# Bringing the row maxima of causal attention to their places: two narrow copies, or one wide copy and two transfers

## The chip, the cores and the metric

The kernel runs on one core of a Trainium2 chip. The metric is the device time of one execution in microseconds (us); the times are taken from three runs of the kernel before, and the profile is of one more execution. The engines are named PE (TensorE, matrix products), PEld (its weight loads), DVE (VectorE), ACT (ScalarE), POOL (GpSimd) and SP (SyncE, which here issues the transfers).

## The reference

Eight layers stand one behind the other, each added to the residual stream of 2 x 1024 tokens of width 128. The change is in the seventh, a causal softmax attention with 16 heads of 8 channels and rotary positions:

```python
x = x + _L3_attn_ref(_layernorm(x, axis=-1), L3_attn_Wq, ...)

def _L3_attn_ref(x, Wq, bq, Wk, bk, Wv, bv, Wp, bp):
    B, T, C = x.shape                     # 2, 1024, 128
    H = N_HEAD                            # 16
    D = C // H                            # 8
    ...
    q, k, v = (heads(Wq, bq), heads(Wk, bk), heads(Wv, bv))
    cos, sin = _rope_cos_sin(T, D)
    q = _apply_rope(q, cos, sin)
    k = _apply_rope(k, cos, sin)
    att = jnp.einsum('bhqd,bhkd->bhqk', q, k) * (1.0 / np.sqrt(D))
    causal = jnp.tril(jnp.ones((T, T), bool))
    att = jnp.where(causal[None, None], att, NEG_BIG)
    att = jax.nn.softmax(att, axis=-1)
    y = jnp.einsum('bhqk,bhkd->bhqd', att, v)
    y = y.transpose(0, 2, 1, 3).reshape(B, T, C)
    return jnp.einsum('btc,oc->bto', y, Wp) + bp
```

## The kernel before

The stage is `causal_attention` (line 1560 on). There are 2 batches x 16 heads = 32 sequences of 1024 tokens. Two heads make a pair (one in partitions 0 to 63, one in 64 to 127 of the stacks `q_stack` and `k_stack`, bf16), and two pairs make a quad; there are 8 quads, 4 for each batch. A head's channels are split in three bf16 parts, so that bf16 products keep f32 precision.

For every quad the scores are computed twice.

- The first scores (`first`, line 1691 on) have queries in partitions: 24 units a quad, each one a score tile of both heads of a pair with up to 512 keys, in one of two pairs of PSUM banks (`first_ps`), taken in turn. DVE takes their maxima over keys (`maxima`, line 1857) into `cau_tops`. When the quad's last unit is done, DVE combines the maxima and splits them in three bf16 parts (`top3`).
- PE turns these with the identity (`turn_tops`, line 1714): 16 transposes into a bank pair that is read as bf16, 2048 values in each partition. Of each head three rows are wanted, partitions 32 to 34 and 96 to 98.
- DVE copies the rows to the same partitions of `q_stack` (`copy_rows`, line 1868), one copy for each head, 3 partitions by 2048. Their product with constant rows of `k_stack` subtracts the maximum from the second scores.
- The second scores (`second`, line 1733, mask products at line 1738) have keys in partitions, 20 steps a quad. ACT takes their exponential (line 1826), and PE multiplies these with the values (`attend`, line 1751). Sums and values of a quad are turned back (line 1760), divided (lines 1876 and 1881), and for a whole batch turned and projected (lines 1768, 1778 and 1779).

The order is written out in the code and is the same on each engine. First units run 11 units ahead of the quad's second scores. In step x of quad n PE does the second scores of the step, then 0 to 2 first units of a later quad (`per_step`), in step 13 the transposes of quad n + 1's maxima, and then the value products of earlier steps. Position 13 is `rows_at`; the first quad's transposes stand behind unit 25, ahead of all steps.

Everything that goes through the two bank pairs of `first_ps` has a number (`positions`): first units, the turned maxima, the turned sums and the projections. PE's `claim` waits until the item two numbers before has been taken by DVE (semaphore `taken`). For a bank pair of turned maxima it waits also for `second_rows`, which the second copy raises. `second` waits for both at its first step.

SP's program in this stage writes the last parts of the stacks to DRAM and loads those of the second batch (lines 1340 and 1355), and is then done.

Of the kernel before, what the change touches and what calls it, by code (L numbers as in the profile page):

```python
# [8 lines left out]
BF16 = mybir.dt.bfloat16  # L9
# [5 lines left out]
BATCH, SEQ, D = 2, 1024, 128  # L15
# [9 lines left out]
def wait_from(eng, sem, value):  # L25


    if not isinstance(value, int) or value > 0:
        eng.wait_ge(sem, value)
# [1313 lines left out]
def load_rows(sp, scratch, stacks, written, stacked, b):  # L1343

    for k in range(2):
        for half in range(2):
            sp.wait_ge(written[k][half], 16 * len(PRODUCT_RUNS) * (b + 1))
    for part in range(2):
        pairs = slice(b * HEADS // 2 + 4 * part, b * HEADS // 2 + 4 * part + 4)
        for k, stack in enumerate(stacks):  # L1350
            rows = scratch[k][:, :, b * SEQ:(b + 1) * SEQ].rearrange("(h d) r t -> (d r) h t", d=DH)
            for h in range(2):
                heads = rows[:, 8 * part + h:8 * part + 8:2, :]
                for lo, hi, at in ((0, TOP_AT, 0), (TOP_AT, ROWS, TOP_AT + 3)):
                    sp.dma_start(stack[64 * h + at:64 * h + at + hi - lo, pairs, :],
                                 heads[lo:hi]).then_inc(stacked[2 * b + part], 16)
# [196 lines left out]
QUADS = NARROW // 4  # L1553
# [6 lines left out]
def causal_attention(nc, c, q_stack, k_stack, v, raw, w_out, b_out, stacked, parts, pending):  # L1560
# [21 lines left out]
    with ExitStack() as ctx:  # L1582
# [7 lines left out]
        tops = sb("tops", [P, 2, 2, TPB, 2])  # L1590
# [3 lines left out]
        sums = [sb(f"sums{k}", [P, BANK]) for k in range(2)]  # L1594
        inverse = [sb(f"inverse{k}", [P, 4 * 4]) for k in range(2)]
        o, ot = c.xn, c.xt
        first_ps = [c.ps[:, 2 * k:2 * k + 2, :] for k in range(2)]
        second_ps = [c.bank(4 + k) for k in range(3)]
        av_ps = c.bank(7)
# [17 lines left out]
        def top_rows(h):  # L1617
            return slice(64 * h + TOP_AT, 64 * h + TOP_AT + 3)
# [48 lines left out]
            return where  # L1667

        at_item = positions()
        tops_at = {i: item[1] for item, i in at_item.items() if item[0] == "tops"}  # L1670

        @block.sync
        def _(sp):
            scratch, written, split = pending
            for k in range(2):
                sp.wait_ge(split[k], 5 * CHUNKS)
                store_rows(sp, scratch, parts, written, k, CHUNKS - 1)
            load_rows(sp, scratch, (q_stack, k_stack), written, stacked, 1)

        @block.tensor  # L1680
        def _(pe):
            def claim(*item):

                i = at_item[item]
                if i >= 2:
                    pe.wait_ge(taken, i - 1)
                    if i - 2 in tops_at:
                        pe.wait_ge(second_rows, tops_at[i - 2] + 1)
                return first_ps[i % 2]

            def first(u):
# [26 lines left out]
            def second(n, x):  # L1718
                iq, jj, p = second_steps[x]
                gp = 2 * n + p  # L1720
                if x == 0:
                    pe.wait_ge(taken, at_item["tops", n] + 1)
                    pe.wait_ge(second_rows, n + 1)
                unit = 2 * (n * steps + x)
                wait_from(pe, exp_done, unit - 1)
                for s in range(2):
                    j = 2 * jj + s
                    diagonal = jj == iq
                    late = diagonal and s == 1
                    q0 = iq * 2 * P + (P if late else 0)  # L1730
                    at, width = s * 2 * P, P if late else 2 * P
                    for h in range(2):
                        mm = pe.matmul(second_ps[(unit + h) % 3][:, at:at + width], k_stack[rows_of(h), gp, j * P:(j + 1) * P],  # L1733
                                       q_stack[rows_of(h), gp, q0:q0 + width], start=True, stop=not diagonal)
                    if diagonal:
                        for half in range(2):
                            for h in range(2):
                                mm = pe.matmul(second_ps[(unit + h) % 3][:, at:at + P], masks[rows_of(h), 0, half, :],
                                               masks[rows_of(h), 2, half, :], start=False, stop=half == 1)
                mm.then_inc(s2_done, 1)  # L1740
# [104 lines left out]
        @block.vector  # L1845
        def _(dve):
            def serve(*item):

                i = at_item[item]
                dve.wait_ge(given, i + 1)  # L1850
                return first_ps[i % 2]

            def maxima(u):
                n, x = divmod(u, per_quad)
                p, (t, lo, hi) = x // per_pair, first_units[x % per_pair]
                src = serve("first", u)
                dve.tensor_reduce(tops[:, lo // BANK, p, t, :], src[:, :, 0:hi - lo], AX.X, ALU.max).then_inc(taken, 1)  # L1857
                if x == per_quad - 1:
                    dve.wait_ge(taken, at_item["first", u] + 1)
                    dve.tensor_tensor(top[:, :, :, :], tops[:, 0, :, :, :], tops[:, 1, :, :, :], ALU.max).then_inc(top_step, 1)  # L1860
                    dve.wait_ge(top_step, 6 * n + 1)
                    split_in_three(dve, [top3[:, :, :, TOP_AT + k::64] for k in range(3)], top_rest[:, :, :, :],
                                   top[:, :, :, :], top_step, 6 * n + 1)

            def copy_rows(n):
                src = serve("tops", n)
                for h in range(2):
                    dve.tensor_copy(q_stack[top_rows(h), 2 * n:2 * n + 2, :],
                                    src[top_rows(h), :, :].bitcast(BF16)).then_inc(taken if h == 0 else second_rows, 1)

            def norm(n, half):
                src = serve("norm", n, half)[:, 0, :].rearrange("p (t h r) -> p t h r", t=4, h=4)
                inv = inverse[half][:, :].rearrange("p (t h o) -> p t h o", t=4, h=4)
                if n:
                    dve.wait_ge(taken, at_item["norm", n - 1, half] + 1)
                dve.reciprocal(inv, src[:, :, :, DH:DH + 1]).then_inc(inverted, 1)
                dve.wait_ge(inverted, 2 * n + half + 1)
                t0 = n // quads_per_batch * TPB + 4 * half
                head = n % quads_per_batch * 4
                dst = o[:, t0:t0 + 4, head * DH:(head + 4) * DH].rearrange("p t (h d) -> p t h d", d=DH)  # L1880
                dve.tensor_tensor(dst, src[:, :, :, 0:DH], inv.to_broadcast([P, 4, 4, DH]), ALU.mult).then_inc(taken, 1)

            def copy_turned(b, g):
                src = serve("turn", b, g)
                at = b * SEQ + g * BANK
                dve.tensor_copy(ot[:, at:at + BANK], src[:, 0, :]).then_inc(taken, 1)

            def add(b, g):
                src = serve("project", b, g)
                t = b * TPB + g * TPC  # L1890
                x = c.x[:, t:t + TPC, :].rearrange("p t d -> p (t d)")
                dve.tensor_tensor(x, x, src[:, 0, :], ALU.add).then_inc(taken, 1)

            def out(item):
                if item[0] == "turn":
                    copy_turned(*item[1:])
                else:
                    add(*item[1:])

            dve.memset(top3[:, :, :, :], 0.0).then_inc(setup, 1)  # L1900
            dve.memset(tops[:, :, :, :, :], -3e38).then_inc(setup, 1)
            dve.tensor_copy(masks[:, :, :, :].rearrange("p a b i -> p (a b i)"), raw[:, :]).then_inc(setup, 1)
            dve.sem_inc(setup, 1)
            dve.wait_ge(setup, 4)
            for u in range(per_quad + ahead):
                maxima(u)
                if u == per_quad + 1:
                    copy_rows(0)
            for n in range(QUADS):
                for x in range(steps):  # L1910
                    for u in units_of_step(n, x):
                        maxima(u)
                    if tops_of_step(n, x):
                        copy_rows(n + 1)
                    for m, half in norms_of_step(n, x):
                        norm(m, half)
                    for item in out_items(n, x):
                        out(item)
            norm(QUADS - 1, 1)
            for item in last_items:  # L1920
                out(item)
# [1009 lines left out]
```

## Time and profile before

| | |
|---|---|
| timed runs | 2203.42, 2195.53 and 2198.08 us, median 2198.08 us |
| profiled execution | 2198.18 us, its span 2196.3 us, mean granted clock of PE 0.888 |
| busy in the span | PE 1751.9 us (80%), DVE 1449.5 (66%), ACT 1027.5 (47%), POOL 162.3 (7%) |
| the stage, 1680 to 1990 us | PE 260.02 us busy, DVE 217.72, ACT 167.77, clock 0.87 |

The span is the time from the first to the last instruction. A share of busy time is a mean over stages that have different limits, so the stage of the change is read by itself. The granted clock is a share of 2.4 GHz and has two levels, 1.00 (2.4 GHz) and 0.50 (1.2 GHz); a value between is a mean over a stretch. PE's busy time includes products that overlap. "Idle before" names what released an engine after a wait, as far as semaphore events show it.

### The profile page before, as it was taken

The page shows a single profiled execution, that of the slowest core. Times are in us where ns is not written, and L with a number is a line of the kernel's source. Part 1 is how long each engine was busy: PE and PEld are TensorE (multiplying, and loading weights), DVE is VectorE, ACT ScalarE, POOL GpSimd, SP SyncE. Part 2 cuts the span into 40 slices and gives each one's busy share as a digit, 9 for nine tenths or more (in the row PEclk, how much of TensorE's full clock was granted, in tenths as well). Part 3 has the DMA queues.
Part 4 walks back from the last instruction along what each step waited for, and adds up shares of the span by engine and source line. Part 5 has one row for each costly group of instructions (what it writes and reads, how often), then busy time and mean ns, then how long its engine had stood idle before and what let it go on. Part 6 is the DMA issues. An engine that isn't in the chain of part 4 may idle for free. (4 is left out here: it accounts for less than half of the span.)

```text
span 2196.3 us, 43504 instructions
## 1 busy us (share of the span) xinstructions
PE 1751.9 (80%) x17447; PEld 988.3 (45%) x17447; DVE 1449.5 (66%) x2826; ACT 1027.5 (47%) x1899; POOL 162.3 (7%) x143
## 2 busy tenths in 40 slices
PE   4734478998999389985599999999685789886998
PEld 2523334443444256653145555555452344444665
DVE  5477756665666557778988777770338888644666
ACT  3123236664666322232188777778320466572221
POOL 0000000220121120004000000000123000000000
PEclk9666689999999679997599999999796799896999
DMA  1000000000000000017200000000108200000001
GB/s 38 0 0 0 0 28 1 1 2 1 1 1 1 1 15 18 21 34 186 44 2 3 2 2 3 2 2 3 36 9 195 36 2 2 2 2 8 18 21 30
DMA packets 32098, 42.57 MB, mean 19 GB/s; under 512 B 3876, under 2 KB 23608, under 8 KB 31800
## 3 DMA queue, kind: packets, MB, share of 16 engines
q1 hardware_dynamic: 31928, 40.13, 7.4%
q8 instruction: 128, 2.10, 0.4%
q14 instruction: 42, 0.34, 0.1%
HBM read 26.49 MB, written 13.63 MB: 18 GB/s over the span
## 5 line engine op out<-in xcount | busy, mean ns | idle before, releaser
L2523 DVE TENSOR_REDUCE blm_tops<-psum 128x16 f32<-128x1024 f32 x256 | 301.6, 1220 | 50.7 <-PE psum L2289 50.0
L2443 ACT ACTIVATE blm_e<-psum 128x512 f32<-128x512 f32 x512 | 271.3, 602 | 34.8 <-PE psum L2319 34.0
L946 ACT ACTIVATE wide_e<-psum,wide_minus_top 128x1024 f32<-128x1024 f32 x128 | 143.4, 1120 | 135.5 <-DVE wide_minus_top L1031 135.5
L1826 ACT ACTIVATE cau_e<-psum 128x512 f32<-128x512 f32 (+1 forms) x320 | 160.5, 555 | 90.7 <-PE psum L1733 65.5
L1857 DVE TENSOR_REDUCE cau_tops<-psum 128x2 f32<-128x1024 f32 (+1 forms) x192 | 174.1, 952 | 24.1 <-PE psum L1705 12.2
L1031 DVE TENSOR_REDUCE wide_minus_top<-psum 128x1 f32<-128x1024 f32 x128 | 150.8, 1220 | 35.6 <-PE psum L848 35.6
L439 DVE SCALAR_TENSOR_TENSOR x_res<-psum,moe_comb,x_res 128x128 f32<-128x128 f32 x528 | 148.6, 344 | 37.2 <-PE psum L382 35.9
L382 PEld LDWEIGHTS psum<-moe_w,moe_prod 128*128 128x128 f32 x1056 | 138.4, 191 | 62.5 <-issue 62.0
L848 PE MATMUL psum<-wide_kt,wide_qt 64*128 64x512 f32 x512 | 146.8, 650 | 23.3 <-ACT wide_e L946 12.6
L1036 DVE COPY wide_et<-psum 128x512 f32<-128x512 f32 x128 | 88.5, 692 | 113.4 <-PE psum L866 109.4
L392 PE MATMUL psum<-x_norm_t,moe_w 128*128 128x512 f32 x264 | 138.0, 605 | 9.6 <-DMA moe_w<-in_l3f_weights_dram 8.8
L2289 PE MATMUL psum<-blk_k_stack,blk_q_stack 64*128 64x512 bf16 x512 | 106.0, 421 | 45.2 <-DVE blm_tops L2523 30.3
L382 PE MATMUL psum<-moe_w,moe_prod 128*128 128x128 f32 x1056 | 139.3, 275 | 0.0
L2329 PE MATMUL psum<-blm_e,blk_v 128*32 128x256 f32 x2048 | 137.7, 385 | 0.4 <-ACT blm_e L2443 0.3
L2314 PE MATMUL psum<-blk_q_stack,blk_k_stack 64*128 64x256 bf16 x1024 | 129.6, 275 | 9.5 <-ACT blk_ut L2464 4.3
L394 PE MATMUL psum<-x_norm_t,moe_w 128*128 128x512 f32 x264 | 136.6, 599 | 0.0
L2319 PE MATMUL psum<-blk_mask_t,blk_hot 64*128 64x256 bf16 x1024 | 127.8, 271 | 0.0
L866 PEld LDWEIGHTS psum<-identity,wide_e 64*128 64x128 f32 x2048 | 81.4, 142 | 98.9 <-issue 97.9
L882 PE MATMUL psum<-wide_et,wide_v 128*64 128x512 f32 x512 | 123.3, 604 | 0.0
L414 ACT ACTIVATE moe_gated<-psum,moe_w 128x512 f32<-128x512 f32 x68 | 46.7, 687 | 137.6 <-PE psum L392 137.6
L866 PE MATMUL psum<-identity,wide_e 64*128 64x64 f32 x2048 | 90.3, 229 | 18.4 <-ACT wide_outs L962 17.6
L1700 PE MATMUL psum<-rot_k_stack,rot_q_stack 64*128 64x512 bf16 (+3 forms) x384 | 69.2, 367 | 40.2 <-DVE cau_tops L1857 18.8
(350 smaller groups left out, 2846.0 us busy)
## 6 DMA issues: line engine op xcount, KB each, us to landing
moe_w<-in_l1f_weights_dram SPq DMA_DIRECT2D x17, 193.5 KB, 2.4
rows_blk<-blk_ut SPq DMA_DIRECT2D x8, 384.0 KB, 4.8
rows_rot<-rot_parts SPq DMA_DIRECT2D x8, 384.0 KB, 4.7
moe_w<-in_l3f_weights_dram SPq DMA_DIRECT2D x16, 192.0 KB, 2.3
rows_blk<-blk_ut SPq DMA_DIRECT2D x8, 256.0 KB, 4.8
blk_q_stack<-rows_blk SPq DMA_DIRECT2D x8, 256.0 KB, 8.9
blk_k_stack<-rows_blk SPq DMA_DIRECT2D x8, 256.0 KB, 11.5
rows_rot<-rot_parts SPq DMA_DIRECT2D x8, 256.0 KB, 4.7
```

The source lines that it names most:

```text
L382: mm = pe.matmul(y_ps[g % 2][:, j * P:(j + 1) * P], prod[g % 2][:, j * P:(j + 1) * P], w[k][:, 2 * P:3 * P], start=True, stop=True)
L392: pe.matmul(a_ps[g % 2], w[k][:, 0:P], x, start=True, stop=True).then_inc(a_ready, 1)
L439: op = dve.scalar_tensor_tensor(c.x[:, t, :], y_ps[g % 2][:, j * P:(j + 1) * P], comb[:, t, e:e + 1] if isinstance(e, int) else comb[:, t, ...
L848: mm = pe.matmul(score_bank(T, h, half), qt[rows, hp, t * P:(t + 1) * P], kt[rows, hp, half * BANK:(half + 1) * BANK], start=True, stop=True)
L866: mm = pe.transpose(turn_ps[j][:, k * dh:(k + 1) * dh], e[h][rows, k // TPC ^ swap, at:at + P], c.ident[rows, dh * j:dh * j + dh])
L946: act.activation(e[h][:, :, :], score_ps(T, h), ACT.Exp, bias=minus_top[:, T, h:h + 1], accum_out=l[:, T, h:h + 1]).then_inc(exp_ready, 1)
L1031: dve.tensor_reduce(minus_top[:, T, h:h + 1], score_ps(T, h), AX.XY, ALU.max, negate=True).then_inc(top_ready, 1)
L1826: act.activation(out[:, 0:width], second_ps[(unit + h) % 3][:, 0:width], ACT.Exp, scale=SCALE).then_inc(exp_done, 1)
L1857: dve.tensor_reduce(tops[:, lo // BANK, p, t, :], src[:, :, 0:hi - lo], AX.X, ALU.max).then_inc(taken, 1)
L2329: mm = pe.matmul(av_ps[32 * j:32 * j + 32, h * 2 * P:(h + 1) * 2 * P], v_window(n, 2 * p + h, 4 * half + j), e[(16 * n + part) % 3][:, h, ...
L2443: act.activation(out, shared("exp", n, x, h), ACT.Exp, scale=SCALE).then_inc(exp_done, 1)
L2523: dve.tensor_reduce(tops[:, 2 * p:2 * p + 2, t, lo // BLK:(lo + BANK) // BLK], src.rearrange("p h (b j) -> p h b j", j=BLK), AX.X, ALU.max ...
```

## The change

For each quad one DVE copy takes the whole turned bank pair, 128 partitions by 2048 bf16, into `staged`. That is the second half of `x_norm_t` (`c.xt`), which holds nothing in this stage until the second batch is turned. Two transfers from SP then bring the three rows of each head to their place in `q_stack`. The copy raises `taken`, which frees the bank pair and releases SP; each transfer raises `second_rows` by 16. PE no longer waits for `second_rows` when it claims the bank pair, only at a quad's first second scores. DVE waits before a copy until the transfers of the quad before have landed, and before it writes the second batch's turned values until all have.

```diff
+        staged = c.xt[:, SEQ:2 * SEQ].bitcast(BF16).rearrange("p (a i) -> p a i", a=2)
...
             load_rows(sp, scratch, (q_stack, k_stack), written, stacked, 1)
+            for n in range(QUADS):
+                sp.wait_ge(taken, at_item["tops", n] + 1)
+                for h in range(2):
+                    sp.dma_start(out=q_stack[top_rows(h), 2 * n:2 * n + 2, :], in_=staged[top_rows(h), :, :]).then_inc(
+                        second_rows, 16)
...
                 if i >= 2:
                     pe.wait_ge(taken, i - 1)
-                    if i - 2 in tops_at:
-                        pe.wait_ge(second_rows, tops_at[i - 2] + 1)
...
                 if x == 0:
-                    pe.wait_ge(taken, at_item["tops", n] + 1)
-                    pe.wait_ge(second_rows, n + 1)
+                    pe.wait_ge(second_rows, 32 * (n + 1))
...
-            def copy_rows(n):
+            def stage_rows(n):
                 src = serve("tops", n)
-                for h in range(2):
-                    dve.tensor_copy(q_stack[top_rows(h), 2 * n:2 * n + 2, :],
-                                    src[top_rows(h), :, :].bitcast(BF16)).then_inc(taken if h == 0 else second_rows, 1)
+                wait_from(dve, second_rows, 32 * n)
+                dve.tensor_copy(staged, src.bitcast(BF16)).then_inc(taken, 1)
...
                 at = b * SEQ + g * BANK
+                if b:
+                    dve.wait_ge(second_rows, 32 * QUADS)
                 dve.tensor_copy(ot[:, at:at + BANK], src[:, 0, :]).then_inc(taken, 1)
```

On DVE, around a quad's step 13, the order before is this (L1857 are the maxima, L1876 and L1881 divide a finished quad, L1868 are the copies):

```order
L1857 TENSOR_REDUCE cau_tops<-psum 128x2 x2
L1876 RECIPROCAL cau_inverse<-psum 128x16
L1881 TENSOR_TENSOR x_norm<-psum,cau_inverse 128x4x32
L1868 COPY rot_q_stack<-psum 3x2048 x2
L1857 TENSOR_REDUCE cau_tops<-psum 128x2 x17
```

After the change the same place reads so (L1859, L1877, L1882 and L1870 are the same four lines):

```order
L1859 TENSOR_REDUCE cau_tops<-psum 128x2 x2
L1877 RECIPROCAL cau_inverse<-psum 128x16
L1882 TENSOR_TENSOR x_norm<-psum,cau_inverse 128x4x32
L1870 COPY x_norm_t<-psum 128x2048
L1859 TENSOR_REDUCE cau_tops<-psum 128x2 x17
```

The two copies have become one, into `x_norm_t`, at the same place. On SP, the end of the stage's program before (L1355 loads the second batch's stacks, L1582 leaves the stage, L2663 is the next stage's first load):

```order
L1355 DMA rot_q_stack<-rows_rot 16x4x1024
L1355 DMA rot_k_stack<-rows_rot 32x4x1024
L1355 DMA rot_k_stack<-rows_rot 16x4x1024
L1582 UNCONDITIONAL_BRANCH
L131 UNCONDITIONAL_BRANCH
L2663 DMA moe_l3f_gate<-in_l3f_gate_dram 128x8
```

And after:

```order
L1355 DMA rot_q_stack<-rows_rot 16x4x1024
L1355 DMA rot_k_stack<-rows_rot 32x4x1024
L1355 DMA rot_k_stack<-rows_rot 16x4x1024
L1682 DMA rot_q_stack<-x_norm_t 3x2048 x16
L1582 UNCONDITIONAL_BRANCH
L131 UNCONDITIONAL_BRANCH
L2666 DMA moe_l3f_gate<-in_l3f_gate_dram 128x8
```

Sixteen transfers of three rows have come behind the loads, two for each quad. PE's instructions stand in the same order before and after; only their waits differ.

## Rows read from the trace of the kernel before

**Rows 1.** The page's head.

```profile
span 2196.3 us, 43504 instructions
```

**Rows 2.** Windows: stretch, us, busy PE, PEld, DVE, ACT, POOL, PE's clock, DMA.

```profile
1680.00:1728.00 48.00, 28.49 (x242) 13.33 (x244) 39.11 (x50) 5.17 (x9) 0.00 (x0) 0.50 0.69 146
...
1728.00:1732.00 4.00, 3.84 (x56) 2.18 (x52) 3.12 (x4) 1.87 (x6) 0.00 (x0) 0.64 0.00 0
...
1767.00:1798.10 31.10, 27.36 (x444) 14.11 (x442) 26.42 (x37) 20.77 (x42) 0.00 (x0) 1.00 0.01 2
...
1864.00:1884.00 20.00, 18.82 (x124) 11.26 (x123) 6.05 (x14) 3.92 (x8) 0.00 (x0) 0.50 0.00 1
```

**Rows 3.** Waits, 1680 to 1990 us: us in total, times, longest.

```profile
PE psum L1700 <- DVE cau_tops L1857: 18.8, 34, 0.9
...
PE psum L1700 <- DVE rot_q_stack L1868: 6.1, 7, 2.0
```

**Rows 4.** Line 1868: the copies' shortest, median and longest in ns.

```profile
L1868 DVE COPY rot_q_stack<-psum x16: 1217/1224/1231, 1710.4 to 1947.4; 3x2048 bf16<-3x2048 bf16 x16
```

**Rows 5.** Timeline around a steady pair of copies: start, length, engine, line.

```profile
1774.76 2.48 DVE L1868 COPY rot_q_stack<-psum 3x2048 bf16<-3x2048 bf16 x2 [0.74 <-PE psum L1714]
...
1775.22 0.39 PE L1733 MATMUL psum<-rot_q_stack,rot_k_stack 64*128 64x256 bf16 x4
1775.45 0.33 PE L1700 MATMUL psum<-rot_k_stack,rot_q_stack 64*128 64x384 bf16 x2
...
1775.66 2.17 ACT L1826 ACTIVATE cau_e<-psum 128x512 f32<-128x512 f32 x4 [0.81 <-PE psum L1733]
...
1776.31 0.39 PE L1733 MATMUL psum<-rot_q_stack,rot_k_stack 64*128 64x256 bf16 x4
...
1777.27 0.96 DVE L1857 TENSOR_REDUCE cau_tops<-psum 128x2 f32<-128x768 f32 x1
...
1777.39 0.39 PE L1700 MATMUL psum<-rot_k_stack,rot_q_stack 64*128 64x512 bf16 x2 [0.68 <-DVE rot_q_stack L1868]
1777.60 0.29 PE L1705 MATMUL psum<-cau_masks 64*128 64x128 bf16 x4
...
1778.15 2.68 DVE L1857 TENSOR_REDUCE cau_tops<-psum 128x2 f32<-128x1024 f32 x3
...
1778.29 0.39 PE L1700 MATMUL psum<-rot_k_stack,rot_q_stack 64*128 64x512 bf16 x2 [0.40 <-DVE cau_tops L1857]
...
1785.55 0.28 PE L1733 MATMUL psum<-rot_q_stack,rot_k_stack 64*128 64x256 bf16 x2
```

**Rows 6.** Timeline around the first pair, and SP's last loads.

```profile
1700.08 1.84 SPq L1355 DMA_DIRECT2D rot_k_stack<-rows_rot  x4
...
1710.43 2.48 DVE L1868 COPY rot_q_stack<-psum 3x2048 bf16<-3x2048 bf16 x2 [1.38 <-PE psum L1714]
...
1713.05 0.61 PE L1700 MATMUL psum<-rot_k_stack,rot_q_stack 64*128 64x512 bf16 x2 [2.01 <-DVE rot_q_stack L1868]
...
1713.91 1.23 DVE L1857 TENSOR_REDUCE cau_tops<-psum 128x2 f32<-128x1024 f32 x1
...
1720.59 0.42 PE L1733 MATMUL psum<-rot_q_stack,rot_k_stack 64*128 64x256 bf16 x2
```

**Rows 7.** Timeline around the eighth pair.

```profile
1946.19 2.48 DVE L1868 COPY rot_q_stack<-psum 3x2048 bf16<-3x2048 bf16 x2 [0.74 <-PE psum L1714]
...
1953.39 0.28 PE L1733 MATMUL psum<-rot_q_stack,rot_k_stack 64*128 64x256 bf16 x2
```

**Rows 8.** Transfers: number, KB of each, median us from issue to landing.

```profile
moe_w<-in_l3f_weights_dram SPq DMA_DIRECT2D x16, 192.0 KB, 2.3
...
rot_k_stack<-rows_rot SPq DMA_DIRECT2D x8, 128.0 KB, 10.2
```

**Rows 9.** Groups by line and form, 1680 to 1990 us: busy us, mean ns.

```profile
L1857 DVE TENSOR_REDUCE cau_tops<-psum 128x2 f32<-128x1024 f32 x96 | 115.0, 1219 | 12.5 <-PE psum L1700 10.3 <-PE psum L1705 0.8
...
L1857 DVE TENSOR_REDUCE cau_tops<-psum 128x2 f32<-128x512 f32 x32 | 22.0, 686 | 5.8 <-PE psum L1705 5.8
```

More of the change, by code:

```diff
@@ L1669, in causal_attention @@
         at_item = positions()
-        tops_at = {i: item[1] for item, i in at_item.items() if item[0] == "tops"}
         @block.sync
@@ L1907, in _ @@
                 if u == per_quad + 1:
-                    copy_rows(0)
+                    stage_rows(0)
             for n in range(QUADS):
@@ L1913, in _ @@
                     if tops_of_step(n, x):
-                        copy_rows(n + 1)
+                        stage_rows(n + 1)
                     for m, half in norms_of_step(n, x):
```

## The prediction, made before the changed kernel ran

> **What bounds the kernel now.** I read the page's head first: the span is 2196.3 us [rows 1], the profiled execution took 2198.18 us, so 1.9 us lie around the span; the three timed runs have the median 2198.08 us, 0.1 us away, and a gain on the profiled execution is taken off the median unchanged. The change touches one stage, the causal attention, the seventh of eight.
>
> Next come the windows of that stage [rows 2]. The reader is to see three regimes. From 1680 to 1728 us TensorE (PE) runs at the granted clock 0.50, 1.2 GHz, and VectorE (DVE) is busy 39.1 of 48 us. In the steady state one quad takes 31.1 us at clock 1.00 (2.4 GHz): PE 27.4, DVE 26.4, ScalarE (ACT) 20.8 us busy. No engine is full; the three pace one another. From 1864 to 1884 us, around the projection of the first batch, PE is at 0.50 again and fills 18.8 of 20 us.
>
> Third, the waits [rows 3]: at line 1700 PE waited 6.1 us, 7 times, for the two copies of line 1868, at most 2.0 us; so 2.0 once and about 0.68 six times. It also waited 18.8 us for the maxima of line 1857, some of which stand behind the copies on DVE. There are 16 copies of 1.22 us [rows 4], 8 pairs. Seven pairs are waited for; the eighth is not.
>
> Last, the timeline around one pair [rows 5], because a wait of 0.68 us behind a copy of 1.22 us tells that PE gets back less than DVE does. Call the unit whose maxima follow the copies M1 (768 wide), the next units A and B. DVE: the pair 1774.76 to 1777.24, M1 at 1777.27, A at 1778.15. PE: step 14's scores 1775.22, M1's product 1775.45, step 15's scores 1776.31, A 1777.39 (0.68 late, waiting for the pair), B 1778.29 (0.40 late, waiting for M1's maxima).
>
> **The change part by part.**
>
> *One copy instead of two.* It removes 8 copies of 1.22 us, 9.8 us of DVE. The new copy has 128 partitions for 3, but the same 2048 bf16 from PSUM per partition. No row shows it with 128 partitions. From one side, it costs the same 1.22 us; less is excluded, since each partition still passes 2048 elements in that type. From the other side: f32 maxima over 128 partitions cost 686 ns for 512 and 1219 ns for 1024 elements [rows 9], 1.04 ns an element; one element at a time, 2048 would be 1.219 + 1024 x 1.04 ns = 2.29 us. I take 1.22 us, since its row is the same operation, types and elements per partition, and differs only in partitions.
>
> *What comes back at a steady pair.* The copy ends at 1774.76 + 1.22 = 1775.98. M1's product starts at 1775.45 and takes no longer than A's below, 0.55 us, so M1's maxima start at 1776.0 instead of 1777.27 and end at 1776.97, 1.26 us earlier. A cannot move as far: PE does it after step 15's scores, and these at 1776.31 wait for ACT's exponential of step 14 (start 1775.66, four in 2.17 us, so the first ends at 1776.20), which the copy does not touch. After scores PE goes on to the next unit 0.23 us later (1775.22 to 1775.45), so A starts at 1776.54 instead of 1777.39. A's result takes 0.55 us (product from 1777.39, mask products until 1777.89, and 0.05 to reach the next engine, as from step 14's scores, over at 1775.61, to ACT at 1775.66), so its maxima start at 1777.09 instead of 1778.15: 1.06 us earlier, after 0.1 us of new DVE idle. B waits for M1's maxima and comes 1.25 us earlier, so it is not the later one. From there DVE's maxima release PE's next units, and these ACT's; ACT's own four exponentials are over by 1777.83, before the next scores reach it. All that follows depends on these, and nothing from outside enters the loop. So 1.06 us is kept to the next pair. Six pairs are like this, by the 7 waits: 6 x 1.06 = 6.4 us.
>
> *The first pair* [rows 6], at the low clock: the pair ends at 1712.91, A's product, which waited 2.01 us for it, starts at 1713.05 and A's maxima at 1713.91, with M1's maxima and nothing else between. All move by the second copy and its gap, 1.26 us.
>
> *The eighth pair* [rows 7] has no maxima behind it; PE and ACT run on without it: 0.
>
> Sum: 6.4 + 1.26 = 7.6 us.
>
> *Two transfers a quad.* SP issues 16, all behind its loads of the second batch. The second scores of a quad now wait for both landings; behind that wait stands all of PE's stream, and so ACT and DVE. The margin, from the copy's end to the scores that use the rows, already moved by the gain: first quad 1720.59 - 1.26 - 1711.65 = 7.7 us; steady 1785.55 - 1.06 - 1775.98 = 8.5 us; eighth 1953.39 - 1947.41 = 6.0 us. No row shows a transfer from SBUF to SBUF. From below: 192 KB of expert weights land 2.3 us after issue [rows 8]; these are 12 KB. From above: 10.2 us for the 128 KB parts of the K stack, which queue in a burst. The new ones come alone, so I take 2.3 us, plus 0.46 us for the second issue (four issues took 1.84 us [rows 6]) and 0.1 for the wait: 2.9 us, hidden everywhere. For the first quad, the last load is issued by 1701.92 us and at 10.2 us lands by about 1712.1, before the new ones need the queue. If the cover were gone, each us beyond the margin would cost a us in each quad.
>
> The Trainium skill ("DMA: Bandwidth & Descriptors", Why a DMA increments its semaphore by 16 and not by 1) speaks against this part: a transfer is spread over the largest number of engines up to 16 that divides the slowest dimension on both sides, and over the lowest-numbered ones. Three rows would then use three engines, the same three for both transfers. By it the two run one behind the other, an estimate of 2 x 2.3 = 4.6 us in place of 2.9; the sum by either is 7.6 us, as both lie under the smallest margin, but the eighth quad's then keeps only 1.4 us, and late transfers, the rival below, would have a chance of 0.10 for its 0.08. No row here shows a three-row transfer.
>
> *Waits.* PE loses one wait per quad at line 1700's claim. DVE gains one, for the previous quad's transfers, issued a quad (31 us) before; it stands behind the wait for PE's transposes, and behind it are the copy and the maxima. The last turned copies also wait, for transfers that PE's last quad has waited for already. I cost these at 0, since what they wait for is long done; with transfers of 10.7 us that still holds.
>
> **The rivals.**
>
> *PE sets the pace (0.16).* PE is busy 27.4 of 31.1 us, more than DVE. If a shorter DVE only waits later, what returns is PE's recorded wait, 6.1 us: 2192.0 us. For it: the even load. Against: B's wait of 0.40 us also lies behind the pair, and 0.68 + 0.40 = 1.08 is the shift found above.
>
> *The wide copy goes one element at a time (0.05).* 2.29 us for 2.48 leaves 0.19 us a pair, 7 x 0.19 = 1.3: 2196.8 us. Against: the equal row.
>
> *The transfers are late (0.08): slower.* With landings L after the copy's end, the waits are (L - 7.7) + 6 (L - 8.5) + (L - 6.0) = 8 L - 64.7 us. At 10.2 + 0.5 = 10.7 us that is 20.9 us, less 7.6: 2211.4 us. It turns the gain at L = 9.0 us and is slower by over 0.3% from 9.9 us. For it: the loads of the stacks land after 10 us, and no transfer like the new ones has been seen. Against: those come in a burst, and sixteen times the bytes land in 2.3 us.
>
> *The clock (0.14).* PE was at 1.2 GHz for 20 us around the projection [rows 2], 18.8 us of them busy; at 2.4 GHz the same work would be some 9.4 us. The clock rose about 1730 us (0.64 from 1728 to 1732 [rows 2]), once the second scores and value products had begun beside the maxima. The change moves both places by 1 to 6 us against whatever decides it. One such stretch more or less is up to 9.4 us either way: 2181 to 2200 us. Both signs are as likely, and the three runs, 2195.5 to 2203.4, show this much play unchanged.
>
> **How the numbers follow.** Forecast 2198.1 - 7.6 = 2190.5 us, chance 0.57; its own range 2187.5 to 2193.5 us, as the shift of the clock's rise is worth up to 1.3 us and the runs differ by several. A measurement here tells about 0.3%, 6.6 us, from no change: faster is under 2191.5, slower over 2204.7 us. The forecast lies 1 us inside, so of its 0.57 I give 0.48 to faster and 0.09 to the same; of the clock's 0.14, 0.07 faster, 0.06 same, 0.01 slower; PE's pace and the slow copy, 0.21, are the same; late transfers 0.08 slower. Together 0.55, 0.36, 0.09. The range 2185 to 2197 us holds the forecast, PE's pace, the slow copy and most of the clock's cases.
>
> **What would show it.** Right: 8 copies of about 1.22 us; maxima directly behind; steady quads of 30.0 us between copies instead of 31.1; PE waiting almost not at all at A; the maxima of A starting after a short wait for PE; transfers landing in 2 to 5 us; no wait of the quad's first scores on a transfer. Wrong: a copy of over 1.3 us; first scores released by a DMA; or steady quads of 31 us with the copy's share reappearing as DVE idle.

## The result: the time and profile after the change

The median went from 2195.71 us (2193.4 to 2203.42, six runs) to 2187.49 us (2184.31 to 2189.92, six runs). The ratio is 0.9959, its 95% interval 0.9943 to 0.9975: 8.2 us less. A second measurement of the same two kernels, below, gave 0.995. The span went from 2196.3 us [rows 1] to 2185.7 us.

The new copies (line, engine, count, shortest/median/longest ns, first and last start) and who waited for them:

```profile
L1870 DVE COPY x_norm_t<-psum x8: 1224/1225/1225, 1713.5 to 1937.9; 128x2048 bf16<-128x2048 bf16 x8
...
  PEld psum L1703: 0.9, 1
  PE psum L1703: 0.7, 1
```

128 partitions cost 1225 ns where three cost 1224 [rows 4]. The only wait for a copy is one of 0.7 us at the first pair; before there were seven, 6.1 us [rows 3].

The timeline around the same steady pair, which answers to [rows 5] (start, length, engine, line):

```profile
1774.74 1.23 DVE L1870 COPY x_norm_t<-psum 128x2048 bf16<-128x2048 bf16 x1 [0.74 <-PE psum L1717]
...
1775.64 2.17 ACT L1828 ACTIVATE cau_e<-psum 128x512 f32<-128x512 f32 x4 [0.81 <-PE psum L1735]
...
1775.91 0.96 DVE L1859 TENSOR_REDUCE cau_tops<-psum 128x2 f32<-128x768 f32 x1
1775.99 1.32 SPq L1682 DMA_DIRECT2D rot_q_stack<-x_norm_t  x2
...
1776.29 0.39 PE L1735 MATMUL psum<-rot_q_stack,rot_k_stack 64*128 64x256 bf16 x4
...
1776.52 0.38 PE L1703 MATMUL psum<-rot_k_stack,rot_q_stack 64*128 64x512 bf16 x2
...
1776.93 0.39 PE L1703 MATMUL psum<-rot_k_stack,rot_q_stack 64*128 64x512 bf16 x2
...
1777.05 2.69 DVE L1859 TENSOR_REDUCE cau_tops<-psum 128x2 f32<-128x1024 f32 x3 [0.18 <-PE psum L1708]
...
1784.47 0.28 PE L1735 MATMUL psum<-rot_q_stack,rot_k_stack 64*128 64x256 bf16 x2
```

Read it on DVE. From the copy's start to the end of the fourth maxima behind it there are now 1777.05 + 2.69 - 1774.74 = 5.00 us; before, 1777.27 + 3.55 - 1774.76 = 6.06 us, the four maxima standing there in one piece of 3.55 us:

```profile
1777.27 3.55 DVE L1857 TENSOR_REDUCE cau_tops<-psum 128x2 f32<-128x768 f32 x4
```

The copies of the next quads:

```profile
1804.79 1.23 DVE L1870 COPY x_norm_t<-psum 128x2048 bf16<-128x2048 bf16 x1 [0.74 <-PE psum L1717]
1834.84 1.23 DVE L1870 COPY x_norm_t<-psum 128x2048 bf16<-128x2048 bf16 x1 [0.74 <-PE psum L1717]
```

They stand 30.05 us apart, for 31.10 before. The first pair, which answers to [rows 6]:

```profile
1713.49 1.23 DVE L1870 COPY x_norm_t<-psum 128x2048 bf16<-128x2048 bf16 x1 [1.39 <-PE psum L1717]
...
1714.77 0.61 PE L1703 MATMUL psum<-rot_k_stack,rot_q_stack 64*128 64x512 bf16 x2 [0.67 <-DVE x_norm_t L1870]
...
1722.32 0.42 PE L1735 MATMUL psum<-rot_q_stack,rot_k_stack 64*128 64x256 bf16 x2
```

PE's A starts 1.28 us after the copy's start, for 2.62 before.

### The profile page after: what moved, and what is told of

It is laid out like the page before. It is cut to its first block and busy times, and to the rows that moved or that the text cites. A ratio compares the mean times of both kernels' runs of the same rounds, so it can differ in the third digit from the quotient of the medians.

```text
span 2185.7 us, 43513 instructions
## 1 busy us (share of the span) xinstructions
PE 1750.4 (80%) x17447; PEld 986.0 (45%) x17447; DVE 1439.7 (66%) x2818; ACT 1027.4 (47%) x1899; POOL 162.3 (7%) x143
## 5 line engine op out<-in xcount | busy, mean ns | idle before, releaser
L1859 DVE TENSOR_REDUCE cau_tops<-psum 128x2 f32<-128x1024 f32 (+1 forms) x192 | 174.6, 953 | 23.5 <-PE psum L1708 12.2
L439 DVE SCALAR_TENSOR_TENSOR x_res<-psum,moe_comb,x_res 128x128 f32<-128x128 f32 x528 | 148.7, 345 | 37.3 <-PE psum L382 35.9
L414 ACT ACTIVATE moe_gated<-psum 128x512 f32<-128x512 f32 x64 | 38.3, 598 | 130.4 <-PE psum L392 130.4
```

What stands on the lines that cost most here:

```text
L439: op = dve.scalar_tensor_tensor(c.x[:, t, :], y_ps[g % 2][:, j * P:(j + 1) * P], comb[:, t, e:e + 1] if isinstance(e, int) else comb[:, t, ...
```

## The experiments

The theory: what returns per quad is what the chain on DVE, copy and four maxima, gets shorter, down to where PE's order holds unit A behind step 15's scores; transfers cost nothing while they land inside the margin. The rivals: what returns is PE's recorded wait, or the clock's doing; or the transfers take some of it. In what follows the chain is counted from the copy's start to the end of the fourth maxima, and the period from copy to copy in the steady quads: four of the seven intervals between the eight copies, without the first, the last and the one that holds the projection. Where the rows that PE needs are left out, the exponential's scale is a 64th, so that the sums stay finite.

**Half the copy.** The second pair's rows are left out, of the copy and of the transfers. The copy's line:

```diff
-                dve.tensor_copy(staged, src.bitcast(BF16)).then_inc(taken, 1)
+                dve.tensor_copy(staged[:, 0, :], src[:, 0, :].bitcast(BF16)).then_inc(taken, 1)
...
```

> The changed kernel, but the copy takes only the first pair's half of the bank pair (128 x 1024 bf16, about 0.69 us for 1.22) and the transfers bring only that pair's rows; the second pair's maxima are left out, and the exponentials have a smaller scale so that sums stay finite. Theory (PE's order is the limit behind the copy): in a steady quad nothing more comes back, because the maxima behind the copy wait for their product, which ends when the copy of 1.22 us does; 30.05 us between copies as in the changed kernel, only the first quad gains about 0.5 us, total within 0.1% of the changed kernel. Rival (DVE's busy time sets the pace): 1.05 us came back for 1.25 us off DVE, so 0.53 us more off DVE brings 0.45 us a quad: 29.6 us between copies and some 3.5 us less in all.

Measured: 2187.79 us, ratio 0.996 (0.9933 to 0.9988). A steady pair in the timeline of DVE, and the next copy:

```profile
1771.17 0.69 DVE L1870 COPY x_norm_t<-psum 128x1024 bf16<-128x1024 bf16 x1 [0.74 <-PE psum L1717]
1772.35 0.96 DVE L1859 TENSOR_REDUCE cau_tops<-psum 128x2 f32<-128x768 f32 x1 [0.48 <-PE psum L1708]
1773.49 2.69 DVE L1859 TENSOR_REDUCE cau_tops<-psum 128x2 f32<-128x1024 f32 x3 [0.18 <-PE psum L1708]
...
1801.22 0.69 DVE L1870 COPY x_norm_t<-psum 128x1024 bf16<-128x1024 bf16 x1 [0.74 <-PE psum L1717]
```

The copy is 0.54 us shorter and the period is 30.05 us again: DVE waits 0.48 us for PE in its place. So the shift is cut by PE's order, as the prediction had it; a copy shorter than 1.2 us is worth nothing in a steady quad. The first quad gains as expected: 30.73 us to the second copy, for 31.2.

**No transfers.** The sixteen transfers are left out, so the rows never reach the stack. PE waits for the copy alone, and DVE no longer waits for transfers. PE's wait:

```diff
-                    pe.wait_ge(second_rows, 32 * (n + 1))
+                    pe.wait_ge(taken, at_item["tops", n] + 1)
...
```

> The changed kernel without its sixteen transfers; PE's first second scores of a quad wait for the copy alone. The maxima's rows never reach the stack, and the exponentials have a smaller scale so that sums stay finite. Theory (transfers hidden): 30.05 us between copies, total equal to the changed kernel's within 0.2%. Rival (the transfers cost something, by a wait at a quad's first second scores or by crossing PE's reads of the stacks): shorter by 0.1 us or more in every quad.

Measured: 2187.87 us, ratio 0.9964 (0.9942 to 0.9986), period 30.05 us. So the transfers and their waits cost nothing.

**Two, then five transfers more, one behind the other.** SP issues the first head's rows again and waits for each to land, ahead of the two that count.

```diff
+                for r in range(2):
+                    sp.dma_start(out=q_stack[top_rows(0), 2 * n:2 * n + 2, :], in_=staged[top_rows(0), :, :]).then_inc(again, 16)
+                    sp.wait_ge(again, 16 * (2 * n + r + 1))
```

> The changed kernel, but for each quad SP first issues one of its two transfers twice more and waits for each landing, so that the rows are there three landings after the copy instead of one. With the estimate of 2.3 us a landing: 3 x 2.3 + 0.5 = 7.4 us, under the steady margin of 8.5 us and under the first quad's 7.7, over the eighth's 6.0. Theory: 30.05 us between copies, and only the last quad loses about 1.4 us. Rival (landing takes over 3 us): 3 x 3 + 0.5 = 9.5 us, 31 us between copies and more.

Measured: 2188.82 us in one run, period 30.05 us. SP's queue in one quad:

```profile
1743.81 2.76 SPq L1683 DMA_DIRECT2D rot_q_stack<-x_norm_t  x2
1748.01 1.32 SPq L1686 DMA_DIRECT2D rot_q_stack<-x_norm_t  x2
```

Two rounds take 4.20 us, so one transfer has landed 2.1 us after the start of its issue, and an issue lasts 0.66 us. With the two transfers that count (2.78 us, below) the rows are there some 7.0 us behind the copy, for the 7.4 expected. In the last quad PE's second scores wait for them:

```profile
1944.04 0.28 PE L1739 MATMUL psum<-rot_q_stack,rot_k_stack 64*128 64x256 bf16 x2 [1.22 <-DMA rot_q_stack<-x_norm_t]
```

They start 8.31 us behind the copy's start, for 7.20 in the changed kernel: 1.1 us later, where 1.4 were expected. In the first quad, where nothing was expected, they start 0.5 us later (9.32 for 8.83 us). There the two rounds took 5.27 us (issued from 1712.06, the next transfer at 1717.33). The DMA engines still moved the loads of the second batch: their share was 0.88 from 1713 to 1714 us and 0.02 in the next microsecond. In the kernel before, which has no new transfers, it falls in the same way, from 0.94 to 0.23 at 1713 us. That these loads held the first transfer up is likely, and not shown by a run of its own.

> As with three landings, but six: 6 x 2.3 + 0.5 = 14.3 us. Theory (the whole of what exceeds the margin is paid, since PE's stream stands behind the wait): 5.8 us more in each steady quad, 35.9 us between copies, 6.6 in the first and 8.3 in the last, some 50 us in all; at 1.7 us a landing 10.7 us, 2.2 us a quad and 21 us in all. Rival (the other engines' slack takes part of it): under three quarters of the excess over 8.5 us that the trace shows.

Measured: 2247.63 us (2243.25 to 2251.05), ratio 1.023 (1.0194 to 1.0265), period 37.3 to 37.5 us in the first batch: 7.2 to 7.4 us more in a quad where 5.8 were expected. The timeline of one quad, and the windows behind it (stretch, us, busy PE, PEld, DVE, ACT, POOL, PE's clock, DMA):

```profile
1789.59 1.23 DVE L1874 COPY x_norm_t<-psum 128x2048 bf16<-128x2048 bf16 x1 [0.74 <-PE psum L1721]
...
1790.85 9.12 SPq L1683 DMA_DIRECT2D rot_q_stack<-x_norm_t  x5
...
1801.45 1.32 SPq L1686 DMA_DIRECT2D rot_q_stack<-x_norm_t  x2
...
1804.23 0.40 PE L1739 MATMUL psum<-rot_q_stack,rot_k_stack 64*128 64x256 bf16 x2 [4.84 <-DMA rot_q_stack<-x_norm_t]
```

```profile
1801.00:1804.00 3.00, 0.00 (x0) 0.00 (x0) 0.00 (x0) 0.00 (x0) 0.00 (x0) 0.91 0.05 8
1804.00:1807.00 3.00, 2.77 (x30) 1.37 (x32) 1.16 (x1) 0.87 (x2) 0.00 (x0) 0.50 0.00 0
1807.00:1810.00 3.00, 3.00 (x40) 1.62 (x40) 0.49 (x2) 1.28 (x3) 0.00 (x0) 0.50 0.02 5
1810.00:1813.00 3.00, 2.50 (x42) 1.33 (x44) 2.58 (x3) 2.83 (x7) 0.00 (x0) 0.96 0.00 0
```

Five rounds take 10.60 us, 2.1 each. The last two transfers release PE 1804.23 - 1801.45 = 2.78 us after the first of them is issued: 0.66 for the second issue and 2.1 for its landing, so they overlap. PE's wait is the landing less the margin: 1804.23 - 1790.82 - 8.5 = 4.9 us, 4.84 in the row. But the quad pays 7.4 us (1789.59 to 1827.02, for 30.05): after the wait, in which PE did nothing, the granted clock stood at 0.50, 1.2 GHz, for some 6 us. The second batch's steady quad, from the sixth copy to the seventh, tells what that costs. Its wait is the same, 4.85 us, but its stretch at 0.50 is shorter:

```profile
1926.39:1929.80 3.41, 3.40 (x44) 2.00 (x44) 1.23 (x1) 0.87 (x2) 0.00 (x0) 0.51 0.01 2
1929.80:1933.00 3.20, 2.99 (x60) 1.68 (x56) 1.81 (x3) 2.92 (x6) 0.00 (x0) 1.00 0.02 5
```

That quad takes 36.46 us (1911.75 to 1948.21). The first second scores are 4.9 us late in both; behind them the one loses 2.5 us more with 6 us at 0.50, the other 1.5 us with 3.4. A late transfer costs more than its lateness here, and the difference goes with the length of the stretch at 0.50.

**The changed kernel again**, on the chip on which the next three ran.

> The changed kernel once more, as the mate of the next three on one chip. Both theories: 30.05 us from copy to copy in the steady quads, some 8 us less than the kernel before, ratio 0.996. A second question is the clock: in the first profile of this kernel PE was at 0.50 for some 10 us around the projection of the first batch, in that of the kernel before for some 20. If the change itself shortens that stretch, this profile shows 10 us again; if it is chance, it can be 20.

Measured: 2185.21 us for 2196.63 us before, ratio 0.995 (0.9932 to 0.9968), period 30.05 us, the stretch at 0.50 some 10 us.

**The copy twice**, first into an unused half of the buffer.

```diff
+                wait_from(dve, spared, n)
+                dve.tensor_copy(spare, src.bitcast(BF16)).then_inc(spared, 1)
                 dve.tensor_copy(staged, src.bitcast(BF16)).then_inc(taken, 1)
```

> The one copy is made twice, first into an unused half of the buffer. Theory (DVE's time between the transposes and the next unit is what the change gave back): steady period back from 30.05 to 31.1 us, the first pair 1.2 us later, in all 7 to 8 us over the changed kernel, so the time of the kernel before, about 2195 us. Rival (what came back was the removed wait of PE at line 1700, or the clock): period stays under 30.5 us and the time within 3 us of the changed kernel.

Measured: 2191.16 us, 6 us over the changed kernel; ratio to before 0.9974 (0.9958 to 0.999). A steady pair on DVE, PE's A, and the next copy:

```profile
1799.87 1.23 DVE L1873 COPY x_norm_t<-psum 128x2048 bf16<-128x2048 bf16 x1 [0.74 <-PE psum L1719]
...
1801.01 1.21 DVE L1874 COPY x_norm_t<-psum 128x2048 bf16<-128x2048 bf16 x1
...
1802.14 3.54 DVE L1861 TENSOR_REDUCE cau_tops<-psum 128x2 f32<-128x768 f32 x4
...
1802.28 0.39 PE L1705 MATMUL psum<-rot_k_stack,rot_q_stack 64*128 64x512 bf16 x2 [0.47 <-DVE x_norm_t L1874]
...
1830.73 1.23 DVE L1873 COPY x_norm_t<-psum 128x2048 bf16<-128x2048 bf16 x1 [0.74 <-PE psum L1719]
```

The period is 30.86 us: 0.81 of the 1.05 come back, which is neither the theory's 31.1 nor the rival's under 30.5. The chain says why: it is 1802.14 + 3.54 - 1799.87 = 5.81 us, 0.81 more than with one copy and 0.25 less than before. These copies start 1.14 us apart and M1's maxima 1.13 behind the second; before, M1's maxima started 2.51 us after the pair's start, against 2.27 here. So the theory holds with the chain measured, not with two whole copies. PE's wait at A is back too (0.47 us), so this run alone doesn't part chain and wait; the half copy and the next run do.

**Unit A ahead of step 15's second scores** on PE.

```diff
+                    units = units_of_step(n, x)
+                    if x == rows_at + 2 and units:
+                        first(units.pop(0))
...
```

> In a quad's step 15 PE does unit A before the step's second scores instead of behind them. Theory (A is held by PE's order behind scores that wait for ACT): DVE's 0.18 us of idle behind M1's maxima goes, steady period about 29.9 instead of 30.05 us, in all about 1 us less than the changed kernel, too little to tell by time, so it is the period that decides. Rival (DVE waits on something else, or the scores that are now later cost ACT as much): period stays at 30.05 us or rises.

Measured: 2181.91 us, ratio 0.993 (0.9904 to 0.9955). A steady pair on DVE, and the next copy:

```profile
1810.23 1.23 DVE L1873 COPY x_norm_t<-psum 128x2048 bf16<-128x2048 bf16 x1 [0.74 <-PE psum L1717]
1811.40 3.55 DVE L1862 TENSOR_REDUCE cau_tops<-psum 128x2 f32<-128x768 f32 x4
...
1840.00 1.23 DVE L1873 COPY x_norm_t<-psum 128x2048 bf16<-128x2048 bf16 x1 [0.74 <-PE psum L1717]
```

The period is 29.77 us. The idle of 0.18 us is gone, and with it 0.10 more, since the maxima run into one another again: chain 4.72 for 5.00 us. PE's order behind the scores was what held A.

**Packed maxima.** The maxima of both pairs lie in one tile before they are turned; 8 transposes, a copy of 1024 columns and four transfers a quad.

```diff
-                    sp.dma_start(out=q_stack[top_rows(h), 2 * n:2 * n + 2, :], in_=staged[top_rows(h), :, :]).then_inc(
-                        second_rows, 16)
+                    for p in range(2):
+                        at = 64 * h + TOP_AT + 4 * p
+                        sp.dma_start(out=q_stack[top_rows(h), 2 * n + p, :], in_=staged[at:at + 3, 0, :]).then_inc(second_rows, 16)
...
-                dve.tensor_copy(staged, src.bitcast(BF16)).then_inc(taken, 1)
+                dve.tensor_copy(staged[:, 0, :], src[:, 0, :].bitcast(BF16)).then_inc(taken, 1)
```

> The maxima of both pairs lie in one tile before they are turned, so PE makes 8 transposes a quad for 16, the copy has 1024 columns for 2048, and four transfers of 3 rows by 1024 replace two of 3 by 2048. Theory: 8 transposes fewer, 0.07 us each, move PE's stream and step 15's scores up by about 0.53 us a quad, and the shorter copy no longer sets anything: period about 29.5 us, the first pair 0.5 to 1.0 us earlier, in all 4 to 5 us under the changed kernel, about 2183 us. The transfers land by 4.1 us behind the copy (four issues of 0.65 and 2.1 us less one issue) and stay hidden. Rival (ACT or DVE take the place of PE at once): period stays at 30.05 us and the time within 1 us.

Measured: 2182.53 us, ratio 0.9922 (0.9895 to 0.9948), period 29.60 us, 0.45 less for the 0.53 expected: eight transposes take 0.62 us where sixteen took 1.07. First the changed kernel's row, then the packed one's.

```profile
1773.63 1.07 PE L1717 MATMUL psum<-identity_bf,cau_top 128*128 128x128 bf16 x16
```

```profile
1809.07 0.62 PE L1717 MATMUL psum<-identity_bf,cau_top 128*128 128x128 bf16 x8
...
1809.73 0.69 DVE L1869 COPY x_norm_t<-psum 128x1024 bf16<-128x1024 bf16 x1 [0.29 <-PE psum L1717]
...
1812.04 2.69 DVE L1858 TENSOR_REDUCE cau_tops<-psum 128x2 f32<-128x1024 f32 x3 [0.18 <-PE psum L1709]
```

The quad behind the sixth copy took 30.15 us: the mean clock was 0.81 in its first 3 us, and its chain 5.55 us.

**Both edits together.** 

> Packed maxima and the early unit A together. Theory: the gains add, since the one shortens PE's transposes and the other takes the idle out that is left behind M1's maxima, which the packed version still shows as 0.18 us: period 30.05 - 0.45 - 0.28 = 29.3 us, first pair as in the packed version, in all about 2 us under it, about 2180 us. Rival (the early unit's gain is spent once another engine paces the quad): period stays at 29.6 us.

Measured: 2182.11 us, ratio 0.9946 (0.9926 to 0.9965), period 29.33 us; the gains add. By time these three can't be told from the change or from one another, as their intervals overlap; by their periods they are 0.28 to 0.72 us a quad better.

Seven kernels, one sum:

| kernel | chain on DVE, us | period, us | difference |
|---|---|---|---|
| before | 6.06 | 31.10 | 25.04 |
| copy twice | 5.81 | 30.86 | 25.05 |
| changed | 5.00 | 30.05 | 25.05 |
| half the copy | 5.01 | 30.05 | 25.04 |
| early unit | 4.72 | 29.77 | 25.05 |
| packed | 5.00 | 29.60 | 24.60 |
| packed, early unit | 4.73 | 29.33 | 24.60 |

The rest of a quad is the same to 0.01 us, but for the transposes' 0.45; the packed kernel's slower quad fits too (30.15 less 5.55 is 24.60). The chain is the cause, not PE's wait: by the 0.68 us of wait alone the changed period would be 30.42 us, and the early unit shortens it further, though PE waits for a copy no more there than in the changed kernel (0.7 us, at the first pair).

**The kernel before, profiled twice more**, for the clock.

> The kernel before, profiled again for the clock alone. In its first profile PE stood at 0.50 for 20 us around the projection of the first batch; in nine profiles of the changed kernel and its variants for 7 to 14 us. If the change shortens that stretch, this profile shows about 20 us again, and some 3 us of the measured gain are the clock's. If the length is chance, or differs from run to run, it shows 7 to 14 us here too, and the gain is the copies' alone. Period 31.1 us by either.

> The same once more: one profile in which the stretch is about 20 us again, or short, would not tell a rule from chance; two that agree with the first would make a rule likely.

Measured: 2194.51 and 2194.17 us, period 31.10 us. The stretch around the projection in the first of them, and in the changed kernel:

```profile
1864.00:1884.00 20.00, 17.31 (x158) 10.15 (x158) 8.78 (x17) 5.81 (x12) 0.00 (x0) 0.74 0.00 1
```

```profile
1864.00:1884.00 20.00, 17.34 (x154) 9.28 (x154) 9.20 (x18) 6.08 (x12) 0.00 (x0) 0.74 0.01 2
```

Both have some 10 us at 0.50, and the second profile of before has too. The 20 us of [rows 2] belonged to that execution. From the first copy to the eighth the two new profiles of before have 232.67 and 232.70 us, those of the changed kernel 224.44 and 224.40: 8.2 to 8.3 us less, with the clock alike around the projection. [rows 5 to 7] came from a stage that was 3 us longer there (235.76 us).

Two things differ in the clock between the kernels. The first stands behind the first copy. Windows of 4 us, 16 and 20 us behind the first copy of before, then 12 and 16 us behind that of the changed kernel:

```profile
1726.43:1730.43 4.00, 3.84 (x48) 2.55 (x44) 3.29 (x4) 2.31 (x6) 0.00 (x0) 0.50 0.00 0
1730.43:1734.43 4.00, 3.79 (x60) 1.60 (x56) 3.00 (x5) 2.99 (x6) 0.00 (x0) 0.95 0.02 4
```

```profile
1725.49:1729.49 4.00, 3.47 (x43) 2.18 (x41) 1.41 (x3) 2.82 (x7) 0.00 (x0) 0.50 0.00 0
1729.49:1733.49 4.00, 3.63 (x68) 2.13 (x64) 3.60 (x5) 2.56 (x7) 0.00 (x0) 0.91 0.00 0
```

It rises 20.0 to 20.4 us behind the first copy in three profiles of before, 16.7 to 17.3 us in two of the changed kernel. With the copy made twice it rises after 20.1 us; in the other variants after 15.8 to 18.1 us, but for the five transfers, whose first scores come 7 us late. What the rise is worth shows in the maxima behind the first copy. The fifteenth start 17.72 us behind it, for 19.05 in the first new profile of before, 1.33 us sooner, like all from the second on; the seventeenth start at 19.67 for 21.60, 1.93 us sooner. Between them the changed kernel already has 2.4 GHz and the other does not.

The second thing stands behind the eighth copy. From its start to the end of the last second scores, in the first new profile of before and in the changed kernel:

```profile
1942.74:1974.96 32.22, 27.05 (x400) 11.36 (x399) 3.54 (x6) 26.08 (x53) 0.00 (x0) 0.95 0.01 2
```

```profile
1937.93:1968.81 30.88, 25.71 (x400) 10.92 (x400) 2.32 (x5) 26.08 (x53) 0.00 (x0) 1.00 0.01 3
```

The scores of the first six steps start at the same distance from the copy in both, to 0.01 us; then the kernel before falls behind by 1.3 us. All three of its profiles have some 3.4 us at 0.50 there, from about 13 us behind the copy on; both of the changed kernel have 1.00 throughout. What decides this stays open: the half copy, the kernel without transfers and the early unit have no such stretch, the copy made twice, the two transfers more and both packed kernels have it.

## Why the prediction came out as it did, step by step

- *The forecast.* 7.6 us were expected. The traces have 8.2 to 8.3 between first and eighth copy and 1.3 more behind the eighth; the medians of the two measurements stand 8.2 and 11.4 apart. Of the traces' 9.6 us some 7.7 are the copies' (1.34 at the first pair, six times 1.06), and 1.9 the clock's, at two places where the sum had nothing. The time of 2187.49 us lies 3.0 us under the forecast, at the lower end of the likeliest case's own range; 2.4 of these come from the median of before, which went from 2198.08 to 2195.71 us with three more runs.
- *The wide copy at 1.22 us.* Right: 1225 ns. The upper bound of 2.29 us did not come.
- *Six steady pairs at 1.06 us.* Right in mechanism and size: 1.05 each, 30.05 us for the 30.0 said. Two sizes inside it were off and cancelled: DVE's new idle is 0.18 us for 0.1, because M1's maxima came a little earlier than reckoned. They start 0.06 us before the copy's end in the record, where 0.03 us lay behind the pair before. The Trainium skill ("VectorE: DVE Perf Modes", Two Vector instructions with no wait between them) has as a model that an instruction is held until all earlier ones have finished when its input or output starts in another group of 32 partitions than the last one in the same memory. The old copies started at partitions 32 and 96, the new one and the maxima at 0, so by it the old pair and M1 were held and the new M1 is not; the rows and the copy made twice (1.14 us apart for 1.23 us long) agree.
- *The first pair at 1.26 us.* A mis-sized term. A's product moved by 1.34 us, and the interval to the second copy by 1.9 (33.1 to 31.2 us). The rest, some 0.6 us, comes in where the clock rises, 3 to 4 us sooner behind the first copy. The prediction had named the rise, as up to 1.3 us of its range, and not put it into the sum.
- *The eighth pair at 0.* Right for the path: its second scores start 7.20 us behind the copy's start in both (1946.19 to 1953.39, 1937.93 to 1945.13). But the quad behind them took 1.3 us less, by the stretch at 0.50 that only the kernel before had there; such a stretch stood among the rivals and not in the sum.
- *Transfers hidden, 2.9 us.* Hidden, as said, and 2.8 us, though by two terms that were off and cancelled, 0.66 for an issue (0.46 taken) and 2.1 for the landing (2.3 taken). The margins came out as said, 7.6 (7.7 said), 8.5 and 6.0 us. One step in it missed: the last load was to land by about 1712.1 us, before the new transfers need the queue. In the changed kernel the DMA share is still 0.96 from 1715 to 1716 us, behind the first copy's end at 1714.72, and 0.31 in the next microsecond. The margin covered that. The estimate of 4.6 us, drawn from the Trainium skill's page "DMA: Bandwidth & Descriptors" (Why a DMA increments its semaphore by 16 and not by 1), with the two transfers one behind the other, did not come: two took 2.78. That the two would run one behind the other was the prediction's own step; whether they share engines no row here shows.
- *"Each us beyond the margin would cost a us in each quad."* Wrong, though it did not come to bear: 4.84 us of wait cost 7.4 us of period with 6 us at the low clock behind it, and 6.4 with 3.4 us. The price of the rival with late transfers was too low.
- *PE sets the pace.* Fell: 2192.0 us was its time, and the chain, not the 0.68 us of wait, gives every period.
- *The clock, up to 9.4 us either way.* Around the projection it did not differ by kernel. Reading one profile's 20 us as the kernel's own was the fault in that part; it had no share in the sum. The clock's 1.9 us lie elsewhere, behind the first and the eighth copy.

## What to carry to other kernels

Where engines pace one another, follow the chain behind the removed work to the first instruction that cannot move, and take the shift there: here the next maxima started 1.17 us behind the copy's start instead of 2.51, a quad got 1.05 us back, and the rest came only with PE's order changed. A transfer that replaces compute was free here up to its margin, read from the trace as copy's end to first use (7.0 us of 8.5 cost a steady quad nothing); past it, count the clock that falls behind the wait. Take a second profile before a stretch at the low clock is put down to the kernel.

## What was not expected of the hardware

- After about 5 us without work on PE the granted clock was 0.50 for about 6 us in one quad and 3.4 us in another, so that the same wait of 4.84 us cost 7.4 and 6.4.
- The stretch at 0.50 around the projection lasted 20, 10 and 10 us in three profiles of one kernel.
- Some 3.4 us at 0.50 behind the eighth copy, in three profiles of the kernel before and in none of two of the changed one, were worth 1.3 us.
- Two copies of 1.23 us back to back started 1.14 us apart.
